# Order of weight requests on GpSimd and of weight signs on ScalarE in the first up-projection stage

## The diff under test

On GpSimd, the requests for two up weights now come ahead of the job's store and load in the body of a pair, where they came behind them. On ScalarE, of the two weights signed in a pair, only the first is still signed right behind the copy of the first bank; the second is signed behind the second relu. At the start of a stage weight 5, signed at the end of pair 0 before, is signed behind the copy in pair 1, and weights 6 and 7 behind its second relu. Nothing is added or left out.

```diff
                 e.copy(v1, bank_b[:, :]).then_inc(cp_s, 1)
-                if 1 <= n and n + 2 < NPAIR:
+                if n == 1:
+                    sign(c, 5)
+                elif 2 <= n and n + 2 < NPAIR:
                     sign(c, 2 * n + 4)
-                    sign(c, 2 * n + 5)
...
                 e.activation(h2[:, 0:512], bank_e[:, :], AF.Relu, scale=u2).then_inc(relu_s, 1)
+                if n == 1:
+                    sign(c, 6)
+                if 1 <= n and n + 2 < NPAIR:
+                    sign(c, 2 * n + 5)
...
                 if n == 0:
                     sign(c, 4)
-                    sign(c, 5)
...
             for c in range(NCH):
                 for n in range(NPAIR):
+                    if n + 4 < NPAIR:
+                        up_load(c, 2 * n + 8)
+                        up_load(c, 2 * n + 9)
                     if c == 0 and n - 3 in JOBS_AT_PAIR:
                         job_store(JUP + JOBS_AT_PAIR.index(n - 3))
                     if c == 0 and n in JOBS_AT_PAIR:
                         job_load(JUP + JOBS_AT_PAIR.index(n))
-                    if n + 4 < NPAIR:
-                        up_load(c, 2 * n + 8)
-                        up_load(c, 2 * n + 9)
```

## The program it belongs to

```python
xn = layernorm(x)                                   # x: 4 x 4096 x 2048, f32
q, k, v = xn @ Wq.T + bq, xn @ Wk.T + bk, xn @ Wv.T + bv   # 16 query heads, 4 kv heads, D = 128
sq, sk = elu(q) + 1, elu(k) + 1
kv, ksum = sum_s(sk^T v), sum_s(sk)
attn = (sq @ kv) / (sq . ksum + 1e-6)
s = attn @ Wo.T
hidden = relu((xn @ sign(up_weight).T) * up_scale)          # up_weight: 8192 x 2048
ffn = (hidden @ sign(down_weight).T) * down_scale * output_scale
y = x + s * silu(ffn)
```

## Where the time went without the edit

| what | before |
|---|---|
| time, median of three runs | 2342.42 us |
| the profiled execution: its time / its span on the slowest core | 2343.77 / 2342.2 us |
| spans of the eight cores | 2329.3 to 2342.2 us |
| TensorE matmuls busy, share of the span | 2288.9 us, 98% |
| VectorE, ScalarE, GpSimd busy | 52%, 37%, 8% |
| GpSimd's queue (software_dynamic): MB, share of 16 engines | 151.02 MB, 40.8% |
| median landing of an up weight / of a job load into the main buffer | 10.4 / 11.1 us |
| DMA share in 800 to 850, 950 to 1000, 1100 to 1175 us | 0.98, 0.92, 0.63 |

### Its profile

How to read it: one execution, slowest core, us unless ns; L and a number is a source line. 1 busy time by engine, 2 the same in 40 slices (tenths; PEclk the granted TensorE clock), 3 DMA queues, 4 the chain that set the end, 5 groups by cost and what they waited for, 6 DMA issues and landing times.

```text
span 2342.2 us, 32448 instructions; the slowest of 8 cores (2329.3 to 2342.2 us)
## 1 busy us (share of the span) xinstructions
PE 2288.9 (98%) x11136; PEld 1056.0 (45%) x11136; DVE 1216.7 (52%) x1779; ACT 875.1 (37%) x995; POOL 177.2 (8%) x326
## 2 busy tenths in 40 slices
PE   4999999999999999999999999999999999999998
PEld 1555544444444444444444444444444444444443
DVE  3788756654132445555533463636644444356266
ACT  2454436654322556666500010036655551000001
POOL 0000111110110111111100000010000000000000
PEclk7999999999999999999999999999999999999999
DMA  8799757776998899888553454777854425344435
GB/s 213 175 185 203 131 73 119 121 111 100 163 180 205 146 166 186 142 138 143 117 168 113 129 159 131 225 163 171 176 121 90 86 50 175 113 122 141 156 113 162
DMA packets 155870, 338.50 MB, mean 145 GB/s; under 512 B 15296, under 2 KB 72640, under 8 KB 145216
## 3 DMA queue, kind: packets, MB, share of 16 engines
q0 software_dynamic: 58368, 151.02, 40.8%
q1 hardware_dynamic: 95472, 177.25, 25.1%
q10 hardware_dynamic: 1872, 8.17, 1.1%
HBM read 383.56 MB, written 74.45 MB: 196 GB/s over the span
## 4 chain that ended last, share of the span: by engine, by line
PE 92%; DMA 5%; issue 1%; ACT 1%; DVE 1%; POOL 0%; DVEq 0%; ACTq 0%; POOLq 0%; SPq 0%
PE psc L581 32%; PE psc L451 28%; PE psc L437 9%; PE psc L541 9%; PE ps_k L411 5%; PE ps_v L421 5%; DMA ring<-up_pre 3%; DMA big<-wv_cm 1%; PE psc L597 1%; PE ps_tr L380 1%; PE psc L519 1%; PE psc L514 1%; DMA dS<-big 0%; DMA big<-x_own 0%; PE ps_kv L394 0%
## 5 line engine op out<-in xcount | busy, mean ns | idle before, releaser
L451 PE MATMUL psc<-big 128*128 128x512 bf16 x2560 | 566.3, 380 | 11.9 <-ACT big L1154 10.4
L581 PE MATMUL psc<-ring 128*128 128x512 fp8e4 x2432 | 526.2, 379 | 0.0
L451 PEld LDWEIGHTS psc<-big 128*128 128x128 bf16 x2560 | 250.2, 98 | 317.5 <-issue 19.1
L581 PEld LDWEIGHTS psc<-ring 128*128 128x128 bf16 x2432 | 237.9, 98 | 287.0
L1116 ACT ACTIVATE ring<-ring 128x2048 bf16<-128x2048 bf16 x128 | 238.8, 1908 | 37.1 <-DMA ring<-up_pre 37.1
L451 PE MATMUL psc<-big,ring 128*128 128x512 bf16 x1024 | 231.5, 379 | 0.0
L437 PE MATMUL psc<-big,ring 128*128 128x512 bf16 x1024 | 226.2, 379 | 0.0
L775 DVE TENSOR_TENSOR big<-ring 128x1024 bf16<-128x1024 bf16 x320 | 202.8, 686 | 44.0 <-PE psc L541 19.1
L581 PE MATMUL psc<-ring,big 128*128 128x512 fp8e4 x1024 | 222.3, 379 | 0.0
L1123 ACT ACTIVATE big<-big,os_bc 128x512 f32<-128x512 f32 x64 | 42.7, 716 | 441.9 <-DVE big L868 441.9
L451 PEld LDWEIGHTS psc<-big,ring 128*128 128x128 bf16 x1024 | 100.2, 98 | 120.8
(11 more groups left out here) (93 smaller groups left out, 1969.2 us busy)
## 6 DMA issues: line engine op xcount, KB each, us to landing
ring<-up_pre POOLq DMA_DIRECT2D x128, 512.0 KB, 10.4
ring<-dS SPq DMA_DIRECT2D x216, 256.0 KB, 3.1
big<-dn_pre POOLq DMA_DIRECT2D x20, 1024.0 KB, 11.1
big<-x_own SPq DMA_DIRECT2D x16, 1024.0 KB, 6.9
big<-x_oth SPq DMA_DIRECT2D x16, 1024.0 KB, 8.3
big<-x_own SPq DMA_DIRECT2D x64, 256.0 KB, 6.2
y<-big SPq DMA_DIRECT2D x64, 256.0 KB, 5.0
ring<-dn_pre POOLq DMA_DIRECT2D x12, 1024.0 KB, 12.0
```

The source lines that it names most:

```text
L451: mm = e.matmul(bank[:, :], weights[:, w_col + dc * 128:w_col + (dc + 1) * 128], acts[:, start_col + dc * step:start_col + dc * step + 512 ...
L581: mm = e.matmul(banks[t][:, :], acts[:, kk, t * 128:(t + 1) * 128], dslot[dpos(K)][:, kk * 512:(kk + 1) * 512], start=(u == 0 and kk == 0) ...
```

## Expected

The prediction took TensorE to bound the kernel. From 2342.4 us it took 9 for the first-relu waits won and added 16 for later jobs, giving 2349 us, range 2331 to 2368.

## Timing with the edit

The kernel now needs 1.4% more time.

The changed kernel is slower: 1.0135 times the time of before, 95% interval 1.0111 to 1.0159, by runs of 2365.9, 2367.7 and 2386.4 us against 2342.2 to 2343.4 us. The profiled execution took 2367.7 us, with a span of 2366.1 us on the slowest core (2351.0 to 2366.1 over the eight).

What follows compares the result with a forecast made beforehand.

Steps and rivals of the forecast that it cites:

- 8 to 10 us won, the waits for the first relu: First up stage: TensorE's 9.9 us wait for first relu, behind signs of late weights; 8 to 10 us won.
- Two weights ahead of the store take about 8 us of the line, and the store lands, and the next load starts, 6 to 8 us later: Shared queue served in order: two weights take about 8 us; store lands, next load starts 6 to 8 us later.
- About 3 us of slack, then 3 us of cost for each job: TensorE's fourth product needs the copy behind ScalarE's job sign: some 3 us slack, so 6 us delay costs 3 per job.
- 10 to 25 us in all, say 16: First up stage, ten jobs: late loads cost 10 to 25 us, say 16; more while spills fill queues, less later.
- The strongest way to the other side: The store does not really stand behind the two weights, or lands in the job's slack; only waits go: about 2333 us.

## Looking back

### Why the prediction failed in its sum and held in its mechanism

The prediction said 2349 us with a range of 2331 to 2368; the kernel took 2365.9, 2367.7 and 2386.4 us, 1.0135 times the time of before. The main cause is the one that it named: weight requests in front of a job's store make the store and the next job load late, ScalarE waits for that load in program order at the end of pair n + 1 (36.5 us over ten jobs, 0.6 before), and TensorE waits for the copy that stands behind it (27.7 us on core 3, the slowest). With the order of requests alone the kernel took 2367.3 to 2371.9 us, with the same wait of ScalarE, 36.0 us. With the sign of a job's first half moved to the next pair and everything else as changed, it took 2335.1 to 2336.3 us, and 0.2 us of TensorE's waits were left on core 3, at most 4.5 on another core. What failed is the size of the cost: 16 us were put for TensorE's waits behind late jobs, which took 27.7, and nothing for the lower clock behind such waits, which took 8.4 more. Point by point:

- *8 to 10 us won, the waits for the first relu.* Right: 9.9 us of such waits before, none after. The moved signs do most of this: with the signs alone moved, TensorE's waits in the stage fell from 10.6 to 3.5 us, those for the first relu to 1.3, and the stage on core 3 from 400.3 to 391.2; with the requests alone moved, 3.3 to 5.2 us of waits for the first relu were left.
- *Two weights ahead of the store take about 8 us of the line, and the store lands, and the next load starts, 6 to 8 us later.* Right in kind, too high on average. In one job the store landed 14.5 us after its last request instead of 5.6, and the load was asked for 17.2 us after the store's first request instead of 8.0, so 9.2 later; but over the nine loads that follow a store this delay was 2.9 to 9.2 us, 5.2 on average. In the first job no store stands ahead: there the load itself came behind the two weights and landed 28.6 us after its request instead of 22.6. The Trainium skill says in "DMA: Bandwidth & Descriptors", section "Anatomy of one DMA — SWDGE (gpsimd) path", that the DMA engines wait for no semaphore and just consume their queues. The trace agrees as far as the order goes: in that one job the two weights, asked for at 862.3 and 862.9, landed within 10.2 us of their requests, and the store's four transfers, asked for from 863.4 to 865.2, took 12.4 to 14.5 us, so none of them passed a weight.
- *About 3 us of slack, then 3 us of cost for each job.* Near: in the job above ScalarE had about 2 us (9.2 of delay, 7.03 of waiting) and TensorE 1 more (6.06 of waiting). Over the nine jobs behind a store, 5.2 us of delay less 3 of slack make 2.2, and TensorE waited 2.3 on average; the first job cost 6.9.
- *10 to 25 us in all, say 16.* This is the step that failed. Ten times 3 us is 30, and it was cut to 16 on the guess that jobs cost more while spills (hidden tiles written to HBM in the first 12 pairs) fill the queues, and less later. The order was right and the weighing wrong: the first four jobs, met while spills run, cost 6.9, 2.3, 6.1 and 2.6 us, 17.8 together and more than the whole term, and the six later ones 2.6, 1.8, 2.0, 2.2, 1.3 and 0, 9.9 together. What makes the early ones dear, the spills or something else of that stretch, no run shows.
- *What was left out: a wait of TensorE costs more than its length.* The clock fell in the wait, and the matmuls behind the longest ran at 0.50, the 1.2 GHz level, until after 815; behind five of the nine waits the next 32 matmuls took longer than 7.07 us, and in all the stage's matmuls were 8.4 us longer. The Trainium skill tells of a gate that follows how busy TensorE has been, in "TensorE: Matmul & The Clock Gate", section "Part 1: The HAM clock gate". The trace agrees, with 0.50 behind 6.9 us of waiting and 1.00 again after some 6 us of matmuls.

With both terms at their measured size the sum closes: 2342.4 - 10.6 of old waits + 27.7 of new + 8.4 of slower matmuls = 2367.9 us, where the profiled execution took 2367.7. It closes more tightly than it should, since these terms add up to 25.5 us and the core's whole span grew by 23.9. That two runs still lie just under the top of the range, 2368, is luck and no merit of the sum: the waits alone were above the 25 us that their term had at most, and the range had nothing for the clock.

The strongest way to the other side, that the store does not stand behind the weights, did not hold. A kernel with the store in front of the weights and the load behind them lay between, at 2345.4 to 2351.0 us: in the job above the load took 15.1 us instead of 10.5 since the weights were ahead of it, yet landed 4.6 us earlier after the store's request, as the weights moved while GpSimd waited for the store. Whether weights delay a store by their place in the queue or by the bandwidth that they take was not separated. That the late load alone, with no reordering at all, costs this much was not tried by itself.

Of the two halves of the change only the moved signs were worth having: with them alone the kernel took 2330.6 to 2334.9 us, the shortest of all, where the kernel before took 2339.9 to 2348.9.

### What to carry to other kernels

A request that is moved forward on a shared queue can be paid for by those it passes (here 5.2 us per passed store on average): follow each passed transfer to the engine that meets it, and compare its delay with the slack there, not with the waits that the move removes. An engine that works in program order should not stop for a transfer right ahead of something that the bottleneck engine needs soon, if the transfer could be met later; here the place of one sign was worth 37.5 us of stage time on one core and 31.5 between the slowest cores. Count such a cost per occurrence times the number of occurrences, and weigh early and late ones apart; for TensorE add the matmuls that run at the lower clock behind the wait (8.4 us here). And test the two halves of a change each alone.

### What the hardware showed that was not expected

Waits of nearly the same length had different sequels. Behind waits for the copy of 1.84, 2.28, 2.19 and 1.27 us, the next 32 matmuls took 7.07 us; behind 2.01 and 2.55 us they took 8.75. These rows of the timeline of PE in the changed kernel show two of them (the wait is in the brackets):

```profile
851.18 7.07 PE L451 MATMUL psc<-big 128*128 128x512 bf16 x32 [2.28 <-ACT big L1144]
...
1053.51 8.75 PE L451 MATMUL psc<-big 128*128 128x512 bf16 x32 [2.01 <-ACT big L1144]
```

From 1015.2 to 1022 us, behind the wait of 1.84, the granted clock was 1.00; from 1053.6 to 1062, behind that of 2.01, it was 0.80. A wait of 2 us may thus cost 2 or nearly 4, and its length alone does not tell which.
